# Graph attention in plain fp32 fused with its projection, and multi-head attention with regrouped additions and reordered first loads

**Profiler page.** One profiled execution on the slowest core, in us unless ns is written; L12 is line 12 of the kernel. 1 busy time (PEld: TensorE's weight loads), 2 busy tenths in 40 slices (PEclk: granted clock), 3 DMA queues, 4 the chain that ended last, 5 costly groups with the idle time before them and its releaser, 6 DMA issues. The chain is left out here.

```text
span 4589.4 us, 70755 instructions
## 1 busy us (share of the span) xinstructions
PE 3759.8 (82%) x20728; PEld 2789.0 (61%) x20728; DVE 2697.6 (59%) x4623; ACT 1718.6 (37%) x2751; POOL 1285.8 (28%) x1072
## 2 busy tenths in 40 slices
PE   4788647589999999999999999998499995994381
PEld 2777632146666656666666666665399993993371
DVE  4898646276766667666766667545433336444264
ACT  3777423103433333333333333344333332330250
POOL 0333100003333333333333333343033332002315
PEclk8999869759999999999999999998699997996696
DMA  2222116710010100101001010000211111542464
GB/s 84 104 104 104 60 50 251 176 35 4 5 39 5 39 6 4 41 3 39 6 11 34 5 39 5 4 0 0 79 55 55 55 55 71 186 163 89 136 202 119
DMA packets 166161, 289.45 MB, mean 63 GB/s; under 512 B 47156, under 2 KB 143782, under 8 KB 156915
## 3 DMA queue, kind: packets, MB, share of 16 engines
q1 hardware_dynamic: 155148, 256.98, 17.9%
q0 software_dynamic: 10864, 30.67, 2.1%
HBM read 214.88 MB, written 72.97 MB: 63 GB/s over the span
## 5 line engine op out<-in xcount | busy, mean ns | idle before, releaser
L1173 ACT ACTIVATE at_P<-at_S 128x512 f32<-128x512 f32 x1352 | 808.4, 598 | 1060.7 <-PE at_S L1220 931.9
L1063 DVE TENSOR_REDUCE at_part<-at_T 128x512 f32 (+1 forms) x1092 | 726.8, 685 | 535.0 <-PE at_T L1197 530.8
L1048 POOL TENSOR_TENSOR at_even<-at_even,at_P 128x512 f32<-128x512 f32 x568 | 740.5, 1304 | 799.2 <-ACT at_P L1173 783.6
L1235 PE MATMUL at_UR<-at_P,at_V 128*64 128x512 f32 x2496 | 603.3, 601 | 0.0
L1220 PE MATMUL at_S<-at_Qhi,at_Khi 98*128 (+1 forms) x1248 | 530.9, 425 | 1.4 <-ACT at_P L1173 1.4
L1197 PE MATMUL at_T<-at_Khi,at_Qhi 98*128 (+1 forms) x1092 | 441.1, 415 | 66.1 <-DVE at_part L1063 64.0
L1220 PE MATMUL at_S<-at_Qhi,at_Klo 98*128 (+1 forms) x1248 | 493.7, 396 | 0.0
L1220 PE MATMUL at_S<-at_Qlo,at_Khi 98*128 (+1 forms) x1248 | 493.4, 395 | 0.0
L1076 DVE TENSOR_TENSOR at_odd<-at_odd,at_P 128x512 f32<-128x512 f32 x560 | 448.3, 800 | 41.3 <-ACT at_P L1173 30.4
L1235 PEld LDWEIGHTS at_UR<-at_P,at_V 128*64 128x64 f32 x2496 | 184.6, 138 | 366.9 <-issue 343.6
L1045 POOL TENSOR_TENSOR at_even<-at_P 128x512 f32<-128x512 f32 x56 | 71.9, 1284 | 1046.3 <-ACT at_P L1173 921.2
(11 more groups left out here) (321 smaller groups left out, 7863.2 us busy)
## 6 DMA issues: line engine op xcount, KB each, us to landing
ga_adj<-in_adj_dram SPq DMA_DIRECT2D x26, 1664.0 KB, 6.7
ca_adj<-in_adjT_dram SPq DMA_DIRECT2D x26, 1664.0 KB
ed_rows<-combine SPq DMA_DIRECT2D x52, 512.0 KB, 3.7
es_w<-in_L_ffn_W_dram SPq DMA_DIRECT2D x64, 256.0 KB
qc<-lu_hilo SPq DMA_DIRECT2D x32, 416.0 KB, 3.1
kc<-lu_hilo SPq DMA_DIRECT2D x32, 416.0 KB, 3.2
slots_in<-rt_zero POOLq DMA_DIRECT2D x11, 768.0 KB, 14.0
es_x<-slots_in SPq DMA_DIRECT2D x32, 264.0 KB
```

What stands on the lines that cost most here:

```text
L1048: pool.tensor_tensor(even[:, :], even[:, :], Pr[slot_p(kind, j)][:, :], ALU.add).then_inc(even_sum, 1)
L1063: dve.tensor_reduce(part[:, at, n:n + 1].rearrange("p a t -> p (a t)"), Tp[slot][:, :], AX.X, ALU.max).then_inc(top_part, 1)
L1173: act.activation(Pr[slot_p(kind, j)][:, :], Sp[slot_s(kind, j)][:, :], ACT.Exp, scale=SCALE).then_inc(expd, 1)
L1235: done = pe.matmul(Up[half * UP:(half + 1) * UP, :], V[b][:, j, :], Pr[slot_p(kind, j)][:, :], start=(j < 2), stop=(j >= T - 2))
```

**Timings so far.**

- time, median of 3 runs: 4585.66 us (4581.21 to 4589.0)
- the profiled execution's own time: 4591.07 us
- its span, first to last instruction: 4589.4 us
- mean granted TensorE clock: 0.911
- TensorE busy (matmul): 3759.8 us, 82%
- VectorE busy: 2697.6 us, 59%
- ScalarE busy: 1718.6 us, 37%
- GpSimd busy: 1285.8 us, 28%

**Computes.**

```python
# graph attention (first block)
Wh1, Wh2 = h @ W[:IN_C], h @ W[IN_C:]
e = (Wh1 @ a_w)[:, None] + (Wh2 @ a_w)[None, :] + a_b
e = jnp.where(e >= 0, e, 0.2 * e)
e = jnp.where(adj > 0, e, NEG_BIG)
att = jax.nn.softmax(e, axis=1)
return att @ (h @ fc_w + fc_b)

# multi-head attention (second block), 8 heads, 64 + 32 channels of q and k, 64 of v
attn = jax.nn.softmax(jnp.einsum('bhqd,bhkd->bhqk', q, k) * scale, axis=-1)
o = jnp.einsum('bhqk,bhkd->bhqd', attn, v).transpose(0, 2, 1, 3).reshape(b, s, NUM_HEADS * UP_HEAD)
x = o @ w_o + residual
```

**Change tried.** In the graph attention, `gat_project` and `gat_attend` become one function `gat`. The projected rows and the turned weights stay in fp32, with one fp32 product in place of three fp32r ones. The turned groups are copied out once, groups 0 and 2 by ScalarE and groups 1 and 3 by VectorE. VectorE makes the mask (a comparison of the adjacency with zero), ScalarE the leaky part, and GpSimd has no work left. The first adjacency tiles are loaded ahead of the projection's weights, the second row of scores (`s2row`) is made after two projected tiles, and the other tiles' bias additions stand between the first tile's steps.

In the multi-head attention, VectorE's odd additions and its additions of the output are moved to the steps of the value groups (12 and 25), with two single ones at 17 and 21; the maxima are spread anew over the second and the last chunk (33 and 32 in place of 39 and 26); and TensorE's first maxima wait for the high parts of K and Q of head 0 alone, which are loaded first, the others after they have landed.

```diff
+
...
         w2 = st.sb("gp_w2", [P, KD, P])
-        Hb = [st.sb(f"gp_Hb{s}", [P, D]) for s in range(2)]
-        acc = [st.ps(f"gp_acc{s}", [P, FE]) for s in range(2)]
...
+        E = [st.sb(f"ga_E{s}", [P, NP + 1]) for s in range(2)]
...
+        acc = [st.ps(f"ga_acc{s}", [P, 512])[:, 0:D] for s in range(2)]
+        pacc = [st.ps(f"gp_acc{s}", [P, 512])[:, 0:FE] for s in range(2)]
         block = st.block()
...
-            sp.dma_start(a_bc[:, :], row_bcast(A["L0_gnn_a_w"])).then_inc(loaded, 16)
-            sp.dma_start(ab[:, :], A["L0_gnn_a_b"].broadcast_to([P, 1])).then_inc(loaded, 16)
-            sp.dma_start(fcb[:, :], row_bcast(A["L0_gnn_fc_b"])).then_inc(loaded, 16)
-            sp.dma_start(fce[:, :, 0:D], A["L0_gnn_fc_w"].rearrange("(k p) c -> p k c", p=P)).then_inc(loaded, 16)
+            for s in range(2):
+                sp.dma_start(adj[s][:, :], A["adj"][s * P:(s + 1) * P, :]).then_inc(adj_loaded[s], 16)
+                if s == 0:
+                    sp.dma_start(Wp[:, :, :], A["L0_gnn_W"].rearrange("(k p) c -> p k c", p=P)).then_inc(loaded, 16)
+                    sp.dma_start(a_bc[:, :], row_bcast(A["L0_gnn_a_w"])).then_inc(loaded, 16)
+                    sp.dma_start(ab[:, :], A["L0_gnn_a_b"].broadcast_to([P, 1])).then_inc(loaded, 16)
+                    sp.dma_start(fcb[:, :], row_bcast(A["L0_gnn_fc_b"])).then_inc(loaded, 16)
+                    sp.dma_start(fce[:, :, 0:D], A["L0_gnn_fc_w"].rearrange("(k p) c -> p k c", p=P)).then_inc(loaded, 16)
+            with sp.Fori(1, T // 2) as i:
+                for s in range(2):
+                    t = i * 2 + s
+                    sp.wait_ge(summed, t + 1)
+                    sp.wait_ge(masked, t * 2 + 1)
+                    sp.dma_start(adj[s][:, :], A["adj"][bass.ds(t * P, P), :]).then_inc(adj_loaded[s], 16)
...
+            def bias(t):
+                dve.wait_ge(prod, t + 1)
+                dve.tensor_tensor(Hf[:, t:t + 1, :].rearrange("p a d -> p (a d)"), pacc[t % 2][:, 0:D], fcb[:, :], ALU.add)
+                dve.tensor_tensor(s1b[:, t:t + 1], pacc[t % 2][:, D:D + 1], ab[:, :], ALU.add).then_inc(biased, 1)
+
+            def scores(t, s):
+
+                dve.wait_ge(adj_loaded[s], (t - s) * 8 + 16)
+                dve.wait_ge(expd, t + 1)
+                dve.tensor_scalar(z[s][:, 0:N], adj[s][:, 0:N], 0.0, None, ALU.is_le).then_inc(masked, 1)
+                dve.wait_ge(masked, t * 2 + 5)
+                dve.tensor_scalar(s1[:, s:s + 1], s1b[:, bass.ds(t, 1)], SLOPE - 1, None, ALU.mult).then_inc(masked, 1)
+                dve.tensor_tensor_reduce(out=z[s][:, 0:N], in0=z[s][:, 0:N], in1=s2row[:, 0:N], scale=1.0,
+                                         scalar=3e38, op0=ALU.add, op1=ALU.min,
+                                         accum_out=z[s][:, NP:NP + 1]).then_inc(scored, 1)
+
+            def top_of(t, s):
+
+                dve.wait_ge(bent, t * 2 + 4)
+                dve.tensor_scalar(top[:, NM, s:s + 1], z[s][:, NP:NP + 1], UNIT, None, ALU.mult).then_inc(top_done, 1)
+
+            def bend(t, s, half):
+
+                cols = HALVES[half]
+                dve.wait_ge(leaked, t * 2 + (half + 1))
+                dve.tensor_tensor(z[s][:, cols], E[s][:, cols], z[s][:, cols], ALU.min).then_inc(bent, 1)
+
+            def add(t, s):
+
+                at = bass.ds(t, 1)
+                dve.wait_ge(inv_done, t + 1)
+                dve.wait_ge(used, t * G + (G + 2))
+                dve.scalar_tensor_tensor(core.X[:, at, :], acc[s][:, :], top[:, INV, s:s + 1], core.X[:, at, :],
+                                         ALU.mult, ALU.add).then_inc(added, 1)
+
+            def tile(t, s, ahead):
+                for g in range(G):
+                    if g % 2:
+                        dve.wait_ge(turned, t * G + (g + 1))
+                        dve.wait_ge(used, t * G + (g + 1))
+                        n = GROUPS[g]
+                        dve.tensor_copy(W[1][:, 0:n, :], turn[1][:, 0:n, :]).then_inc(kept[1], 1)
+                    if g < 2 and ahead >= 1:
+                        bend(t + 1, 1 - s, g)
+                    if g == 1 and ahead >= 1:
+                        top_of(t + 1, 1 - s)
+                    if g == 1 and not (isinstance(t, int) and t == 0):
+                        add(t - 1, 1 - s)
+                    if g == 2 and ahead >= 2:
+                        scores(t + 2, s)
+                dve.wait_ge(expd, t + 3)
+                dve.reciprocal(top[:, INV, s:s + 1], top[:, SUM, s:s + 1]).then_inc(inv_done, 1)
+
+            for s in range(2):
+                dve.memset(z[s][:, N:NP], FAR).then_inc(bent, 1)
             dve.memset(ones[:, :], 1.0).then_inc(w_ready, 1)
             dve.wait_ge(loaded, 16 * 5)
...
+            bias(0)
+            bias(1)
+            dve.wait_ge(biased, 2 + 2)
+            dve.wait_ge(row_done, NCH + 2)
+            dve.wait_ge(bent, 2)
             scores(0, 0)
-            relu(0, 0, 0)
-            relu(0, 0, 1)
+            for t in range(2, 5):
+                bias(t)
+            bend(0, 0, 0)
+            bias(5)
+            bias(6)
+            bend(0, 0, 1)
+            bias(7)
+            bias(8)
+            top_of(0, 0)
+            for t in range(9, 14):
+                bias(t)
             scores(1, 1)
+            for t in range(14, T):
+                bias(t)
+            dve.wait_ge(biased, T + 2)
             for s in range(2):
...
-
             def degrees(t, s):
                 act.wait_ge(adj_loaded[s], (t - s) * 8 + 16)
                 act.wait_ge(e_free, t + 1)
                 act.activation(E[s][:, 0:N], adj[s][:, 0:N], ACT.Copy, accum_out=degree[:, bass.ds(t, 1)]).then_inc(summed, 1)
...
+            def leak(t, s, half):
+
+                cols = HALVES[half]
+                act.wait_ge(scored, t + 1)
+                act.wait_ge(summed, t + 3)
+                act.activation(E[s][:, cols], z[s][:, cols], ACT.Identity, scale=SLOPE, bias=s1[:, s:s + 1]).then_inc(leaked, 1)
+
             def weights(t, s):
-                act.wait_ge(scored, t * 2 + 4)
-                act.wait_ge(summed, t + 3)
-                act.activation(E[s][:, 0:N], z[s][:, :], ACT.Exp, scale=-UNIT, bias=top[:, NM, s:s + 1],
+                act.wait_ge(top_done, t + 1)
+                act.activation(E[s][:, 0:NP], z[s][:, 0:NP], ACT.Exp, scale=-UNIT, bias=top[:, NM, s:s + 1],
                                accum_out=top[:, SUM, s:s + 1]).then_inc(expd, 1)
-            def high(t, g):
+            def keep(t, g):
                 act.wait_ge(turned, t * G + (g + 1))
                 act.wait_ge(used, t * G + (g + 1))
                 n = GROUPS[g]
-                act.activation(Phi[g % 2][:, 0:n, :], turn[g % 2][:, 0:n, :], ACT.Copy).then_inc(hi_done, 1)
+                act.activation(W[0][:, 0:n, :], turn[0][:, 0:n, :], ACT.Copy).then_inc(kept[0], 1)
             def tile(t, s, ahead):
...
-                if ahead >= 2:
-                    mask(t + 2, s)
-                high(t, 1)
-                high(t, 2)
+                keep(t, 0)
+                if ahead >= 1:
+                    leak(t + 1, 1 - s, 0)
+                    leak(t + 1, 1 - s, 1)
+                keep(t, 2)
                 if ahead >= 1:
                     weights(t + 1, 1 - s)
-                high(t, 3)
                 if ahead >= 2:
                     degrees(t + 2, s)
             act.sem_inc(summed, 2)
...
             degrees(0, 0)
+            with act.Fori(0, NCH // 2) as i:
+                for s in range(2):
+                    c = i * 2 + s
+                    act.wait_ge(row_prod, c + 1)
+                    act.activation(s2row[:, bass.ds(c * CH, CH)], row[s], ACT.Copy).then_inc(row_done, 1)
+            act.wait_ge(row_done, NCH + 2)
+            degrees(1, 1)
+            leak(0, 0, 0)
+            leak(0, 0, 1)
             weights(0, 0)
-            degrees(1, 1)
             with act.Fori(0, T // 2 - 1) as i:
...
+            def project(t):
+                pe.wait_ge(biased, t + 1)
+                for k in range(KD):
+                    done = pe.matmul(pacc[t % 2], XT[:, k, t * P:(t + 1) * P], fce[:, k, :],
+                                     start=(k == 0), stop=(k == KD - 1))
+                done.then_inc(prod, 1)
+
...
                 if g == 0:
...
+                pe.wait_ge(kept[g % 2], t * 2 + (g // 2 + 1))
                 for n in range(GROUPS[g]):
...
             def product(t, s, g):
                 if g == 0:
                     pe.wait_ge(added, t + 1)
-                pe.wait_ge(lo_done, t * G + (g + 3))
+                pe.wait_ge(kept[g % 2], t * 2 + (g // 2 + 2))
                 for n in range(GROUPS[g]):
                     j = first[g] + n
-                    for w, h in ((Phi, Hhi), (Plo, Hhi), (Phi, Hlo)):
-                        done = pe.matmul(acc[s][:, :], w[g % 2][:, n, :], h[:, j, :],
-                                         start=(j == 0 and w is Phi and h is Hhi), stop=(j == T - 1 and h is Hlo))
```

(125 more changed lines are left out.)

120 lines of the change are left out of this document (5 added, 115 removed).

**After the run.** Change in run time: -2.4%.

The changed kernel takes 4470.55 us (median of 4 runs, 4466.71 to 4473.37) against 4583.43 us for the kernel before on the same chip (4571.29 to 4589.0): a ratio of 0.9757, 95% interval 0.9735 to 0.9779, 113 us less. The profiled executions span 4466.4 and 4589.4 us, 123 us apart, since that one execution of before lies at the slow end of its runs.

A forecast was written before the change was run, and what follows sets the result against it. TensorE was taken to set the multi-head attention's time, held up by VectorE, and to bound the changed graph attention's tile. From 4585.7 us, 115 (heads), 19 (first loads), 23 (tiles) and 18 (fusing) came off: 4410 us, range 4355 to 4475.

The forecast's parts named there:

- 115 us for the heads: Multi-head attention: TensorE's waits for VectorE's maxima and the low clock behind them nearly all go; 130 to 140 us, 115 counted.
- 18 us for the fused start: Graph attention: fusing starts the adjacency load and first scores under the projection, saving about 18 us.
- The step that failed: Multi-head attention: most additions moved beside the value products, five taking 3.6 us of 6.22, so nearly all maxima waits go.
- 20 us per 1000 for the low clock: Multi-head attention, 1600 to 2600 us: about 20 us lost to the clock falling behind waits, beside 39 us idle.
- The graph attention's tiles: Graph attention: TensorE's 13.0 us a tile become 15.2 with fp32 products and bound it; 0.9 us by 26, 23 us saved.
- The first loads: Multi-head attention's start: first maxima wait 44.57 us for fixed loads; waiting for the high parts alone frees about 19 us.
- The way to a slower kernel: fp32 tile chained over three engines takes 21 us, adding 127, and grouped additions delay maxima as before: 4675 us; slower 0.04.

**Why the prediction was right in direction and 60 us too low.**

Forecast were 4410 us, range 4355 to 4475, faster with a chance of 0.95. Measured were 4470.55 us, 113 us less than before: the direction held, the time lies just inside the upper end, and two of the four terms of the sum, 115 us for the heads and 18 us for the fused start, were more than twice what came.

**The main cause of what was measured.** The gain has three parts: 52 us in the eight heads of the multi-head attention, 43 us in the graph attention and 21 us in the first loads of the multi-head attention, by the stages of the two traces. In the heads more than half came through TensorE's clock: before, it stood at 0.50 (1.2 GHz) for 58 us of them, behind waits for VectorE's maxima, and after the change for none, about 29 us by an estimate at half speed. How often it falls varies: with the graph attention alone changed and the heads' schedule as before it was 44 us. Of the 29, 24 lay in a head's second chunk, where VectorE has 33 maxima to reduce in place of 39. That chunk gave 49.5 us over the heads, and the last chunk, which took the other six over, gave 20.4 us back. With the graph attention alone changed the kernel took 4543.4 us (0.9898 of before); with VectorE's additions and the output products of the changed kernel put back at their old steps it took 4504.1 us (0.9820).

**The step that failed: that nearly all of TensorE's waits for the maxima go once most additions stand in the value groups.** The forecast put TensorE's waits for VectorE's maxima, 60.6 us over most of the stage, and the low clock behind them at 115 us saved. The premises held: a group of five additions takes 3.6 us and fits in the 6.22 us of a value group. The conclusion did not: the waits went only from 60.6 us to 42.3 us, and a middle chunk (the third to the sixth of a head's seven) from about 41.2 us to 41.0. Two single additions were left at steps 17 and 21, and each starts 0.03 to 0.04 us after an addition of GpSimd, waits it out, and takes 1.80 us in place of 0.69; TensorE then waits 0.71 and 0.47 us, where it had waited once for 1.50 us. By the Trainium skill, "SBUF — State Buffer", section "Who interferes with whom", a VectorE instruction with two inputs in SBUF contends with a GpSimd instruction that reads SBUF, the contention is an exclusive lock, and the order of issue decides which of the two waits. The trace agrees: an addition that starts while GpSimd's of 1.29 us runs takes what is left of it and 0.55 us more (1.80 us with 1.25 left), one of GpSimd's that starts 0.07 us after one of VectorE takes 1.76 us, and a reduction from PSUM beside GpSimd takes 0.69 us as always. With the two additions moved into the value group as well, the kernel took 4413.6 us (0.9620) and the heads 61.9 us less; with the additions left in place but GpSimd's made one column wide it took 4416.5 us (0.9624), and TensorE's wait fell from 36.9 us to 2.3. So about 115 us were there to be had in the heads: they take 2152.6 us before and 2038.8 us with all additions in the value groups, 113.8 us less. The change reached 52 of them. The trace of before had the sign: in each middle chunk the addition at step 7, ahead of the 1.50 us wait, took 1.80 us, while those at steps 16 to 22 took 0.67 to 0.90 us. What mattered was whether an addition meets GpSimd, and the forecast counted additions.

**The size of that term.** The forecast's sum took all of TensorE's 39 idle us from 1600 to 2600 us for these waits, but 60.6 us over 2300 are 26 per 1000. And it read 20 us per 1000 for the low clock from a mean of 0.98, where the trace has 31 us at a clock of 0.50 in that stretch, about 15 us lost. This part did go, in full. It had not stood in every chunk, though: of the 28 middle chunks that also take maxima three were 42.8 to 43.6 us long with it, the others 41.0 to 42.1 us. That the kernel with all additions in the value groups comes within 2 us of the 115 is therefore in part luck; it also holds what the new spread of the maxima gave.

**The graph attention's tiles: right mechanism, gain too small.** A tile was to be bound by TensorE at 15.2 us in place of 16.2, 23 us in all. TensorE does bound it, busy 98.8%, at 14.85 us, and 34.8 us were saved. The fp32 product came out as reckoned: a group of seven products starts 3.02 us before the turning of the next blocks, 0.43 us each, 11.2 us a tile, against 11.3 forecast. The rest of TensorE's work was put at 3.9 us and is 3.6. The Trainium skill, "FP8 and Floating Point Precision", section "TensorE Precision Notes", gives true fp32 four passes through the array; here a product takes 0.43 us against 0.117 us for one in fp32r, 3.7 times. So the fp32 form costs TensorE 2.1 us a tile over the three products, and the gain comes from the other engines. What held the tile was GpSimd's leg: with its multiplication made one column wide in the kernel before, the first half of VectorE's minimum took 1.94 us in place of 4.41, the tiles 377.4 us in place of 420.9 and the kernel 4541.2 us in place of 4587.0. With 12 of the 26 products a tile left out of the changed kernel a tile still took 13.5 us: TensorE then waits for the exponential (55.8 us in all) and for the copied blocks (34.1 us), so the saving could not have gone much further by a faster product alone.

**The fused start: too large.** Forecast were 18 us, measured 8.1. The adjacency tile now stands ahead of the projection's weights in the queue, VectorE waits for them until 53.5 us, and the first projection starts at 55.8 us in place of 50.0. No run here has the old order of these loads alone, so how much of the missing 10 us it makes is not shown. And TensorE, which needs every tile's bias addition, twice stops behind VectorE's scores (timeline of the changed kernel):

```profile
53.50 0.29 DVE L359 TENSOR_SCALAR gp_a<-gp_a 128x256 f32<-128x256 f32 x1 [12.00 <-DMA gp_fce<-in_L_gnn_fc_w_dram]
...
77.74 7.54 PE L468 MATMUL gp_acc<-gp_fce,ga_XT 128*128 128x258 f32 x20 [5.07 <-DVE s1b L305]
...
97.18 10.67 PE L468 MATMUL gp_acc<-gp_fce,ga_XT 128*128 128x258 f32 x40 [4.77 <-DVE s1b L305]
```

**The first loads: right.** 19 us were forecast; the stage reaches its first maximum 20.9 us earlier, 16.5 us after its first load in place of 37.4. TensorE's wait there fell from 44.6 us to 24.5; with the old order of loads beside the changed graph attention it was 45.7 us.

**The way to a slower kernel** that the forecast named had two halves: a graph attention tile of 21 us, which did not come about, and maxima delayed as much as before. The second is close to what the middle chunks show (two waits of 1.2 us in all for one of 1.50), but it came by the two additions outside the groups, not by the groups.

**What to carry to other kernels.**

Before counting on a regrouping, look at how long each instance of the moved instruction takes, not at its mean: one that takes 1.80 us where its like takes 0.69 may have met another engine, as here, and moving some of them can only move the meeting. An addition with both inputs in SBUF belongs where no GpSimd instruction runs or where TensorE has work of its own, and one left behind can cost what the others gained. And a wait read in one chunk is checked against the length of all chunks before it is multiplied by their number.

**What was not expected.**

A wait of 1.50 us of TensorE is followed by a half clock in some chunks only. Windows of the kernel before, shortly behind two such waits, and of the kernel with the graph attention alone changed, behind another (time, its length, then each engine's busy us and instructions, the granted clock, DMA):

```profile
2010.80:2013.80 3.00, 3.00 (x9) 2.35 (x8) 2.10 (x5) 0.54 (x1) 0.00 (x0) 0.50 0.00 0
...
2053.60:2056.60 3.00, 3.00 (x15) 2.01 (x15) 2.97 (x6) 1.20 (x2) 0.86 (x1) 1.00 0.00 0
```

```profile
1641.80:1644.80 3.00, 3.00 (x15) 2.25 (x15) 2.87 (x7) 0.87 (x2) 0.43 (x1) 1.00 0.00 0
```

The granted clock is 0.50 (1.2 GHz) in the first and 1.00 (2.4 GHz) in the others, with the same wait ahead. Where it falls, the chunk is 1.6 us longer. In the chunks of the changed kernel it fell behind no wait, not even behind two of 1.77 and 1.84 us, and with the same schedule of the heads it was low for 58 us in one kernel and 44 us in another. So a length of wait alone does not tell, in these traces, whether the clock falls.

VectorE's comparison of 3327 fp32 columns with a constant takes 1.88 us, half of the 3.62 us of its addition with a minimum over as many, and less than the 2.47 us by which GpSimd's work beside it had lengthened the first half of the old minimum (4.41 us against 1.94). So moving the mask to VectorE cost less than taking the leaky part off GpSimd gave.
